# Last attention of a four-layer block in two groups of four batches, 32 rows for each batch

### What is the reference?

```python
xt = jnp.transpose(x, (0, 2, 1))
q = xt @ Wq[1]
k = xt @ Wk[1]
v = xt @ Wv[1]
scores = jnp.einsum('bqd,bkd->bqk', q, k) * sqrt_dk_inv
scores = scores * hmask + (1.0 - hmask) * -1e+30
attn = jax.nn.softmax(scores, axis=2) * vmask
head = attn @ v
heads = jnp.tile(head, (1, 1, num_header))
out = heads @ Wo
return jnp.transpose(out, (0, 2, 1))
...
x = x + _L0_cond_ref(x, cond_2048, L0_cond_Wq, L0_cond_Wk, L0_cond_Wv, L0_cond_b)
x = x + _L1_cond_ref(cond_2048, x, L1_cond_W_ih, L1_cond_W_hh, L1_cond_b_ih, L1_cond_b_hh)
x = x + _L2_cond_ref(cond_2048, cond_2048, x, L2_cond_coupling, L2_cond_bias)
x = x + _L3_cond_ref(x, cond_2048, L3_cond_Wq, L3_cond_Wk, L3_cond_Wv, L3_cond_Wo)
```

### What was edited?

The last attention treats batches 0 to 3 and 4 to 7 as two groups. In a group each batch owns 32 partitions: queries, keys, masks, values and sums of four batches share one 128-row tile, and a matmul takes 32 of its rows or writes 32 of them. Keys and values come from one matmul with 32 columns (`w3kv`); the values are transposed from there. The row maxima enter by a matmul that adds to a second projection of the queries in PSUM. The output weights are summed over the 16 equal heads by a matmul with a constant (`fold`) into `wo4`, ahead of the recurrence, so that 8 value columns are enough. The constants of this are built on VectorE ahead of the recurrence; the copies of weights and memsets on GpSimd go. The reciprocal is taken for a group, and outputs are added and stored two batches at a time. Separately, the load of the sigmoid table moves ahead of the GRU's input products. In the diff, removed lines of the old stage are mostly left out.

```diff
         w3 = sb("w3", [P, 3, DH])
-        w3q = sb("w3q", [P, 8, DH])
-        w3k = sb("w3k", [P, 8, DH])
-        w3v = sb("w3v", [P, H, DH])
+        w3q = sb("w3q", [P, 32])
+        w3kv = sb("w3kv", [P, 32])
...
+        fold = sb("fold", [P, 4, 32])
+        wo4 = sb("wo4", [P, P])
+        mask3 = sb("mask3", [P, 2, D])
+        add3 = sb("add3", [P, 2, D])
+        vt3 = sb("vt3", [P, 2, 2, 4, 32])
+        nm3 = sb("nm3", [P, 2, 4, 2, 32])
...
+        t3_bank, s3_bank, st3_bank = bank[4:8], bank[2:6] + [bank[0], bank[6], bank[0], bank[6]], bank[2:6]
+        kv3_bank, v3_bank, y3_bank = (bank[0], bank[6]), (bank[0], bank[6]), (bank[0], bank[6])
+        q3_bank, den3_bank = (bank[1], bank[7]), (bank[1], bank[7])
+        o3_bank = (bank[1], bank[0], bank[7], bank[6])
...
+            for c in range(B // 2):
+                sp.wait_ge(out3_ready, c + 1)
+                sp.dma_start(out[2 * c:2 * c + 2].rearrange("b c t -> c b t"), out3[:, 2 * c:2 * c + 2, :]).then_inc(stored[c % 2], 16)
...
-            for k in range(8):
-                nc.gpsimd.tensor_copy(w3q[:, k, :], w3[:, 0, :]).then_inc(w3_ready, 1)
-                nc.gpsimd.tensor_copy(w3k[:, k, :], w3[:, 1, :]).then_inc(w3_ready, 1)
-            for k in range(H):
-                nc.gpsimd.tensor_copy(w3v[:, k, :], w3[:, 2, :]).then_inc(w3_ready, 1)
...
-            nc.gpsimd.memset(q3[64:128, :, :], 0.0).then_inc(rows3_ready, 1)
-            nc.gpsimd.memset(k3[64:128, :, :], 0.0).then_inc(rows3_ready, 1)
...
+            act.preload_act_table_set("sigmoid_and_others")
             act.wait_ge(prep_ready, 1)
             for m in range(2 * JT):
...
-            act.preload_act_table_set("sigmoid_and_others")
...
+            act.wait_ge(consts3_ready, 1)
+            act_x3(0)
+            act_x3(2)
+            for q in range(2):
+                act_kv3(q)
+                act_q3(q)
+                act_v3(q)
+            act_q3m(0)
+            for g in range(4):
+                act_pt3(g)
+            act_q3m(1)
+            for g in range(4):
+                act_pt3(4 + g)
...
+            for tile in (w3q, w3kv, fold, vt3, nm3):
+                const(nc.vector.memset(tile[:], 0.0))
...
+            dve.wait_ge(wo4_mm, 1)
+            nc.vector.tensor_copy(wo4[:], bank[3][:, 0:P]).then_inc(consts3_ready, 1)
+
             nc.vector.tensor_scalar(p_raw[:], pv[0][:], 1.0, None, ALU.mult).then_inc(p_ready, 1)
...
+            def dve_k3(q):
+                dve.wait_ge(kv3_ready, q + 1)
+                nc.vector.scalar_tensor_tensor(k3[:, q, :], kv3[:, q, :], 1.0 / math.sqrt(DH), mask3[:, q, :], ALU.mult, ALU.mult).then_inc(k3_step, 1)
+                dve.wait_ge(k3_step, q + 1)
+                nc.vector.tensor_tensor(k3[:, q, :], k3[:, q, :], add3[:, q, :], ALU.add).then_inc(k3_ready, 1)
...
+            def dve_rec3(q):
+                dve.wait_ge(den3_mm, q + 1)
+                nc.vector.reciprocal(rec3[:, q, :], den3_bank[q][:, 0:D]).then_inc(rec3_step, 1)
+                dve.wait_ge(rec3_step, 2 * q + 1)
+                nc.vector.tensor_tensor(rec3[:, q, :], rec3[:, q, :], mask3[:, q, :], ALU.mult).then_inc(rec3_step, 1)
...
+            dve_x3(1)
+            dve_x3(3)
+            dve_k3(0)
+            for g in range(4):
+                dve_max3(g)
+            dve_nm3(0)
+            dve_k3(1)
+            for g in range(4):
+                dve_max3(4 + g)
+            dve_nm3(1)
+            dve_rec3(0)
+            dve_heads3(0)
+            dve_out3(0)
+            dve_out3(1)
+            dve_rec3(1)
+            dve_heads3(1)
+            dve_out3(2)
+            dve_out3(3)
...
+            pe.wait_ge(l3_step, 12)
+            nc.tensor.matmul(bank[3][:, 0:P], fold[:].rearrange("p g j -> p (g j)"), wo[:], start=True, stop=True).then_inc(wo4_mm, 1)
+
             pe.wait_ge(weight_parts, 8)
             pe_gru(pe, 0, 0, JT)
...
+            def rows_of(g):
+                return slice(32 * g, 32 * g + 32)
+
+            def x3_natural(c):
+
+                for m in range(4):
+                    mm = nc.tensor.transpose(t3_bank[c][:, P * m:P * m + P], xs[:, :, m % 2, 2 * c + m // 2], ident[:])
                 mm.then_inc(x3_tr, 1)
...
+            def keys3(q):
+
+                pe.wait_ge(x3n_act, q + 1)
+                pe.wait_ge(x3n_dve, q + 1)
+                for g in range(4):
+                    mm = nc.tensor.matmul(kv3_bank[q][rows_of(g), 0:D], w3kv[:], x1[:, 4 * q + g, :], start=True, stop=True)
+                mm.then_inc(kv3_mm, 1)
...
             def scores3(b):
...
+                if q and first == 2:
                     pe.wait_ge(mx3_ready, b)
                 for t in range(2):
...
+                    for g in (first, first + 1):
+                        mm = nc.tensor.matmul(s3_bank[4 * q + g][:, D * t:D * t + D], q3[rows_of(g), q, P * t:P * t + P],
+                                              k3[rows_of(g), q, :], start=True, stop=True)
+                        if t:
+                            mm.then_inc(s3_ready, 1)
+
+            def queries3_again(q):
+
+                pe.wait_ge(q3_ready, q + 1)
+                for g in range(4):
+                    nc.tensor.matmul(q3_bank[q][rows_of(g), 0:D], w3q[:], x1[:, 4 * q + g, :], start=True, stop=False)
+
+            def max_rows3(q):
+
+                pe.wait_ge(nm3_ready, q + 1)
                 for t in range(2):
...
+                    for g in range(4):
+                        mm = nc.tensor.matmul(q3_bank[q][rows_of(g), P * t:P * t + P], nm3[:, q, g, t, :], ident[:], start=False, stop=(t == 1))
+                mm.then_inc(max3_mm, 1)
...
+            def sums3(q):
+
+                pe.wait_ge(pt3_ready, 4 * q + 4)
+                for t in range(2):
+                    for g in range(4):
+                        mm = nc.tensor.matmul(den3_bank[q][rows_of(g), 0:D], ones[:, 0:32], pt3[:, 4 * q + g, D * t:D * t + D],
+                                              start=(t == 0), stop=(t == 1))
+                mm.then_inc(den3_mm, 1)
...
+                        mm = nc.tensor.matmul(y3_bank[q][rows_of(g), 0:D], vt3[:, q, t, g, :], pt3[:, 4 * q + g, D * t:D * t + D],
+                                              start=(t == 0), stop=(t == 1))
+                mm.then_inc(y3_mm, 1)
+
+            def output3(q):
+                pe.wait_ge(heads3_ready, q + 1)
+                for m in range(2):
+                    if m:
+                        pe.wait_ge(out3_first, 2 * q + 2)
+                    for c in range(2):
+                        g = 2 * c + m
+                        nc.tensor.matmul(o3_bank[2 * q + c][:, D * m:D * m + D], wo4[rows_of(g), :], heads3[rows_of(g), q, :],
+                                         start=True, stop=True).then_inc(out3_mm if m else out3_first, 1)
+
+            for c in range(4):
+                x3_natural(c)
+            keys3(0)
+            queries3(0)
+            values3(0)
+            scores3(0)
+            scores3(2)
+            keys3(1)
+            queries3(1)
+            values3(1)
+            queries3_again(0)
+            max_rows3(0)
+            scores3_t(0)
+            scores3_t(2)
+            scores3(4)
+            scores3(6)
+            queries3_again(1)
+            max_rows3(1)
+            scores3_t(4)
+            scores3_t(6)
+            sums3(0)
+            output3(0)
+            sums3(1)
+            output3(1)
```

More of the change, by code:

```diff
@@ L159, in build @@
         w3 = sb("w3", [P, 3, DH])
-        w3q = sb("w3q", [P, 8, DH])
-        w3k = sb("w3k", [P, 8, DH])
-        w3v = sb("w3v", [P, H, DH])
+        w3q = sb("w3q", [P, 32])
+        w3kv = sb("w3kv", [P, 32])
+        row_of = sb("row_of", [P, 32])
+        dim_row = sb("dim_row", [P, 1])
+        dim_of = sb("dim_of", [P, DH])
+        fold = sb("fold", [P, 4, 32])
[4 more added lines that the diff above has]
+        nm3 = sb("nm3", [P, 2, 4, 2, 32])
         wo = sb("wo", [P, P])
@@ L175, in later @@
             return view.rearrange("p (a n) -> p a n", a=shape[0]) if len(shape) == 2 else view
+        kv3 = later(2, D)
+        k3 = later(2, D)
         q3 = later(2, D)
[L178 to L184, removed]
+        q3m = later(2, D)
+        mx3 = later(2, B)
+        pt3 = later(B, 512)
+        rec3 = later(2, D)
         heads3 = later(2, D)
-        out3 = later(2, D)
+        out3 = pt[:].rearrange("p g (k n) -> p (g k) n", k=2)
         mask_dram = nc.dram_tensor("mask_scratch", [PARTS, B, D], BF16, kind="Internal").ap()
@@ L234, in build @@
             sem("p_all_ready"), sem("p_third_ready"), sem("x3_ready"))
[L236 to L243, removed]
+        addrow_ready, l3_step, wo4_mm, consts3_ready = sem("addrow_ready"), sem("l3_step"), sem("wo4_mm"), sem("consts3_ready")
+        x3_tr, x3n_act, x3n_dve = sem("x3_tr"), sem("x3n_act"), sem("x3n_dve")
+        kv3_mm, kv3_ready, k3_step, k3_ready, q3_mm, q3_ready = (
```

(205 more changed lines are left out.)

### What did one profiled run look like?

One profiled execution on the slowest core, in us unless ns is written; L12 is line 12 of the kernel. 1 busy time (PEld: TensorE's weight loads), 2 busy tenths in 40 slices (PEclk: granted clock), 3 DMA queues, 4 the chain that ended last, 5 costly groups with the idle time before them and its releaser, 6 DMA issues.

```text
span 975.0 us, 48752 instructions
## 1 busy us (share of the span) xinstructions
PE 741.2 (76%) x18376; PEld 597.1 (61%) x18376; DVE 799.9 (82%) x5679; ACT 427.7 (44%) x2049; POOL 466.4 (48%) x2213
## 2 busy tenths in 40 slices
PE   4577777877777777777777777777777777777797
PEld 1322323346767677767677777777777777777574
DVE  5667766019999999999999999999999999999466
ACT  2346666344444444444444444444444444444321
POOL 6422222026565656565656565655565656565100
PEclk9779999585555555555555555555555555555799
DMA  8233100000000000000000000000000000000000
GB/s 227 81 100 96 46 4 5 1 1 3 5 4 5 4 4 4 4 4 4 3 5 4 4 4 4 4 5 3 5 4 4 4 4 4 5 4 4 1 17 28
DMA packets 9955, 17.59 MB, mean 18 GB/s; under 512 B 3450, under 2 KB 6328, under 8 KB 9592
## 3 DMA queue, kind: packets, MB, share of 16 engines
q1 hardware_dynamic: 8456, 13.03, 4.8%
q10 hardware_dynamic: 1264, 1.44, 0.4%
HBM read 4.62 MB, written 1.26 MB: 6 GB/s over the span
## 4 chain that ended last, share of the span: by engine, by line
DVE 63%; PE 14%; ACT 13%; issue 6%; SPq 2%; DMA 2%; ACTq 1%; POOL 0%; POOLq 0%; DVEq 0%
DVE tst L666 8%; DVE tst L670 7%; DVE cub L675 6%; DVE base L683 5%; ACT tst L500 5%; DVE u L661 4%; DVE p L686 4%; PE psum L1068 4%; DVE gsum L655 4%; ACT rz L482 3%; PE psum L1131 2%; DVE q L689 2%; DVE p_raw L686 2%; DVE lin_dp L696 2%; ACT pt L571 2%
## 5 line engine op out<-in xcount | busy, mean ns | idle before, releaser
L958 PE MATMUL psum<-tst,cpl_parts 128*128 128x8 bf16 x12288 | 412.6, 169 | 155.7 <-ACT tst L500 155.4
L958 PEld LDWEIGHTS psum<-tst,cpl_parts 128*128 128x128 bf16 x12288 | 371.3, 105 | 188.9 <-ACT tst L500 188.0
L942 PE MATMUL psum<-hst,whh_parts 128*128 128x24 bf16 (+2 forms) x4608 | 159.1, 174 | 7.1 <-DVE hst L651 2.7
L942 PEld LDWEIGHTS psum<-hst,whh_parts 128*128 128x128 bf16 x4608 | 143.6, 104 | 15.2 <-issue 6.0
L500 ACT ACTIVATE tst<-q 128x16 f32<-128x16 f32 x256 | 55.5, 217 | 176.4 <-DVE q L689 176.4
L666 DVE TENSOR_TENSOR tst<-tst 128x16 f32<-128x16 f32 x512 | 94.1, 184 | 29.2 <-ACT tst L500 19.7
L859 DVE TENSOR_REDUCE mx<-psum 128x2 f32<-128x512 f32 x128 | 85.4, 687 | 32.5 <-PE psum L1035 31.2
L670 DVE TENSOR_TENSOR tst<-tst 128x16 f32<-128x16 f32 x512 | 100.2, 196 | 0.0
L683 DVE SCALAR_TENSOR_TENSOR base<-cub,lin 128x16 f32<-128x16 f32 x512 | 86.1, 168 | 0.2
L503 ACT ACTIVATE sq<-q 128x16 f32<-128x16 f32 x384 | 78.6, 205 | 0.0
L360 POOL TENSOR_TENSOR lin_qd<-drive_half,q 128x16 f32<-128x16 f32 x128 | 28.5, 223 | 98.9 <-DVE q L773 98.5
(11 more groups left out here) (175 smaller groups left out, 1531.5 us busy)
## 6 DMA issues: line engine op xcount, KB each, us to landing
qs<-q_parts SPq DMA_DIRECT2D x48, 64.0 KB, 2.0
ks<-k_parts SPq DMA_DIRECT2D x48, 64.0 KB, 2.0
mask<-in_cond ACTq DMA_DIRECT2D x1, 1024.0 KB, 5.3
xn<-in_x SPq DMA_DIRECT2D x1, 1024.0 KB, 7.7
qs<-fill SPq DMA_DIRECT2D x2, 512.0 KB, 8.5
ks<-fill SPq DMA_DIRECT2D x2, 512.0 KB, 11.3
result<-qs SPq DMA_DIRECT2D x8, 128.0 KB, 1.7
whh<-in_L_cond_W_hh SPq DMA_DIRECT2D x1, 768.0 KB
```

Source lines behind the costliest of these rows:

```text
L942: mm = nc.tensor.matmul(gh_ps[:, j, 0:g, :], whh_parts[:, w, k, P * j:P * j + P], h_up[:, 0:g, k, :], start=(w == 0 and k == 0), stop=(w = ...
L958: mm = nc.tensor.matmul(couple_ps[:, o, :], cpl_parts[:, w, k, P * o:P * o + P], t_up[:, g, k, :], start=(g == 0 and w == 0 and k == 0), s ...
```

### How long did it take before?

| what | value |
|---|---|
| median of three executions | 980.11 us (971.41 to 983.1) |
| the profiled execution, its own time | 976.91 us |
| span of the profiled execution | 975.0 us |
| busy: TensorE, VectorE, ScalarE, GpSimd | 76%, 82%, 44%, 48% |
| granted TensorE clock, 230 to 925 us | 0.51 |
| granted TensorE clock, 925 to 965 us | 1.00 |
| TensorE busy, 925 to 965 us | 38.3 of 40 us |
| ScalarE copy of 128x256 f32 in the last stage | 0.37 us |
| ScalarE exponential of 128x512 f32 | 0.60 us |
| VectorE row maxima of 128x512 f32 | 0.68 us |
| VectorE product of 128x256 f32 | 0.42 us |

### What did the forecast say?

The prediction took the last stage to be bound by TensorE and summed its new chain to 37 us against 65, 28 us less, with about 0.8 us gained ahead of the recurrence. It forecast 951 us, 942 to 961.

### Faster or slower?

The edit saved 2.9% of the run time.

The changed kernel takes 950.72 us (median of four executions, 943.91 to 952.18); beside it the kernel before took 978.31 us. The ratio is 0.9712, with a 95% interval of 0.9666 to 0.9759: about 28 us less. The profiled execution took 950.97 us, its span is 949.2 us.

What follows compares the result with a forecast made beforehand.

Steps and rivals of the forecast that it cites:

- a last stage of 37 us: Stage after the recurrence: summed along its new chain to an estimated 37 us against 65, 28 us less.
- the opening: Start of the last stage: 16 transposes at 0.71 / 2 us, 5.7; first projections, eviction and masked keys, 3.3 us.
- the end: Close of the last stage: two rounds of sums, reciprocal, products and output, 5 us each; last add and store, 3.
- TensorE set the pace of the old stage: Old last stage: bound by TensorE, in 6.66 us steps whose chain is almost wholly matmuls, with one 1.76 us reciprocal.
- The price of a small matmul: New last stage: 0.13 us for projections and weighted sums, half price for scores, against about 0.49 us for a full matmul.
- half price: Score matmuls of the last stage: counted at half, since score matmuls on different input rows start together.
- Six reciprocals fewer: Last stage: reciprocals fall from eight to two, saving 6 x 1.76 us of VectorE.
- The middle: Last stage, scores through transposed scores: 6 us for group one, 6.5 for group two, then 2.5 for its exponentials.
- the term for the exponentials: Last stage, after group two's transposed scores: its exponentials were given 2.5 us on the chain.
- Ahead of the recurrence: Before the GRU: the 1.28 us table load leaves the chain, folded output weights add work; about 0.8 us is left.
- The early copies taken from GpSimd: Early in the kernel: the copies taken from GpSimd were already covered by the transfer queue.
- The way to slower: Last stage: 104 32-row matmuls one after another at twice 0.43 us make 89 us, kernel about 1004; slower 0.02.

### Why was the prediction right, and where its terms were off?

The prediction gave 951 us for the measured 950.72, by a last stage of 37 us for the measured 37.8. The mechanism, small matmuls side by side on TensorE, is the measured one. That the total came this close is luck: the opening was sized 2.8 us too long and the end 3.3 us too short, and executions of the kernel differ by 8 us.

**Main cause.** The gain is in the last stage (64.9 to 37.8 us), and most of it comes from matmuls that run side by side on TensorE. With the four output places given up (each matmul writes 128 columns, 96 of them zeros), and the order, the two reciprocals and the number of matmuls kept, the stage took 51.8 us: 14.0 of the 27.1 us are the places. With the 32-row groups given up instead (each score and output matmul reads all 128 rows) it took 44.8 us, 7.0 more than with both. With both given up it took 58.8 us, 21.0 more. These are one trace each, and net of the higher clock that TensorE had in them (0.90 to 0.96 in place of 0.73). The remaining 64.9 - 58.8 = 6.1 us come from the order in two groups, the fewer copies, reciprocals and matmuls together (TensorE busy 51.4 us in place of 55.4); these were not separated.

**TensorE set the pace of the old stage: right, but the chain was misread.** The prediction said that the chain of a step runs almost wholly over matmuls, with one reciprocal; of the 6.66 us only 3.5 are matmuls and 2.9 are VectorE's reciprocal, products and other work. That TensorE set the pace shows elsewhere. It was busy 38.3 of 40 us in the middle of the stage. With its eight reciprocals cut to a quarter of their columns in the old kernel, the chain of a step ran over matmuls alone, the step fell from 6.66 to 6.29 us only, and the whole kernel stood at 0.9978 (0.9952 to 1.0005) of its time.

**The price of a small matmul: right for places, too high for four row groups.** The prediction took 0.13 us for a matmul that writes one of four places. Eight of them took 1.07 us at the full clock, against 3.47 us when each filled 128 columns: 3.2 times as fast. For scores the prediction took half price, as for pairs: 8 x 0.43 / 2 = 1.7 us. Where one pair of row groups was there alone, in group two, whose second pair waits for its banks, four matmuls took 0.88 us, which is half price. Where all four groups were there, eight took 1.16 us, against 3.72 with all rows read: also 3.2 times as fast. The Trainium skill (TensorEngine Tiling (Array Packing), section Theoretical Speedup) gives up to 4 times where a dimension is at most 32; the 3.2 times measured for places and for row groups stay below that.

**Six reciprocals fewer: right, but only behind the packing.** Put back as six idle ones into the new stage, they lengthened it by 12.1 us; all six stood on the chain with 10.0 us, and the rest came with a lower clock. In the old stage 9.6 us less of reciprocals were worth 3.9 us. The Trainium skill (TensorEngine Tiling (Array Packing), section PSUM Bottleneck) says that after a fourfold speedup of TensorE the copy out of PSUM may become the bottleneck. The trace agrees in part: maxima and reciprocals, which read PSUM on VectorE, hold 8.5 us of the new chain, and matmuls still hold 18.8 of its 37.8 us.

**The opening: sized too long.** The prediction gave 9.0 us to the stage up to the first scores; it took 917.58 - 911.38 = 6.2 us. It priced each of 16 transposes at half of the old kernel's first pair, 0.71 / 2 us, which makes 5.7 us. In the trace one transpose lasts 0.42 us, but the next one starts 0.21 us after it, so half of a pair is too much for each: 16 in a row took 3.68 us, 0.23 each, at the same half clock. The projections, the eviction and the masked keys took 2.5 us where 3.3 were given.

**The middle: right for group one, by luck for group two.** Group one was given 6 us and took 6.3. Group two was given 6.5 us and its exponentials 2.5, and together they took 9.1. But the exponentials are not on the chain: they ran on ScalarE from 932.91 to 934.98 us, beside the first sums. So group two alone took 9.1 us, 2.6 more than it was given, in part because most of it ran at the half clock, and the term for the exponentials made up for it.

**The end: sized too short.** Two rounds of sums, reciprocal and output were given 5 us each, and took 12.2 us together; the last add and store were given 3 us, and took 4.1. The first sums ran at the half clock (1.91 us, the second 1.07), the outputs, in two halves with a wait between them, took 1.5 us and 2.0 us, and the adds of group one (1.3 us) stood ahead of the second reciprocal on VectorE.

**Ahead of the recurrence: right, a little low.** With the table load moved away, the time from the last input eviction to the first GRU matmul was 2.39 us and is 1.31, a gain of 1.1 us where 0.8 was forecast. The early copies taken from GpSimd brought nothing to be seen: the score matmuls of the first attention through which the chain of waits runs came at 49.4 us before and at 51.1 us after, behind the same queue of transfers.

**The way to slower did not come.** It needed matmuls that run one after another at the opening's clock. They did not: the clock rose to 1.00 within the opening, and even with both kinds of packing given up the stage was shorter than the old one, 58.8 us against 64.9.

### What carries over to other kernels?

When one engine's busy time fills a stage, first cut its work: 9.6 us of reciprocals taken from the next engine were worth 3.9 us before that here, and 10.0 us of them put back cost 12.1 us after it. Batches whose projections are narrow can share one tile, 32 partitions each, so that both the matmuls into four places and those from 32 rows run side by side, and vector work is paid once for a group; equal weights summed ahead make the narrow columns possible. After such a cut, price the chain again by waits and by both levels of the clock, for the engine that was cut was granted a clock of 0.73 here where it had 0.95 before.

### What was not expected of the hardware?

TensorE lost part of its clock when it was relieved. The granted clock was 0.95 over the old stage, in which it was busy 85% of the time, and is 0.73 over the new one, busy 69%. In windows of the changed kernel (columns as above):

```profile
921.00:926.00 5.00, 2.64 (x40) 1.90 (x40) 2.39 (x6) 2.54 (x5) 0.00 (x0) 1.00 0.01 3
926.00:931.00 5.00, 3.77 (x36) 1.71 (x38) 1.48 (x4) 0.47 (x1) 0.00 (x0) 0.57 0.00 0
931.00:936.00 5.00, 5.00 (x48) 2.47 (x48) 1.15 (x1) 2.07 (x4) 0.00 (x0) 0.50 0.00 0
936.00:941.00 5.00, 3.75 (x48) 1.53 (x40) 3.35 (x6) 0.00 (x0) 0.00 (x0) 0.90 0.06 19
```

At 2.4 GHz TensorE waited for the row maxima, busy 2.64 of 5 us; then, from 926.7 to 937.0 us, it was granted 1.2 GHz (0.50), though it was busy 3.77 and 5.00 of 5 us there. The same instructions show the price on the chain: transposed scores 2.11 us against 1.16, max rows 1.12 against 0.69, sums 1.91 against 1.07, together 2.2 us, an estimate from these rows. With six idle reciprocals put in on VectorE, TensorE had the same instructions and longer waits: it was busy 59% of the stage, its clock was 0.64, and the second sums too took 1.91 us. With all rows read by the score matmuls it was busy 75%, its clock was 0.91, and the first sums took 1.04 us. That fits the cost of giving back the row groups, 7.0 us, which is less than the four groups of score matmuls alone lost, 4 x (3.72 - 1.16) = 10.2 us at the full clock, of which a part also hid under the maxima. That idle time costs the clock is shown by the run with longer waits; how much of it does was not measured.

Four row groups issued as pairs ran nearly as fast as four places: 1.16 us for eight matmuls, where pairs alone would take 1.7. The starts of the records show why. With four groups four records had begun within 0.04 us, where one pair was there two, and with all rows read one (timelines cut to the first 0.04, 0.13 and 0.21 us):

```profile
917.58 0.52 PE L1248 MATMUL psum<-qs 32*128 32x256 f32 x4 [0.44 <-DVE qs L945]
```

```profile
923.67 0.38 PE L1248 MATMUL psum<-qs 32*128 32x256 f32 x2
```

```profile
906.99 0.45 PE L1248 MATMUL psum<-qs 128*128 128x256 f32 x1 [0.58 <-DVE qs L945]
```

In the steady part the next start follows 0.22 us later in all three. So the second pair overlaps the first, although its matmuls stand behind both halves of the first pair in the program. How the four records divide among the four batches they do not say, and no run changed the order of the pairs.
